# A four-layer graph network on one core: one-hots of layers 2 and 3 made during the propagation and kept in memory, another split of the columns, transforms moved

**Trace summary.** The page is one execution under the profiler, slowest core; times in us unless marked ns, Lnnn a source line. Parts: engine busy times, 40 slices in busy tenths (PEclk is TensorE's granted clock), DMA queues, the critical chain, the costliest instruction groups (busy, mean ns, idle before and its releaser), DMA issues.

```text
span 1309.3 us, 32535 instructions
## 1 busy us (share of the span) xinstructions
PE 964.5 (74%) x12016; PEld 728.9 (56%) x12016; DVE 995.7 (76%) x1271; ACT 571.3 (44%) x1383; POOL 638.2 (49%) x445
## 2 busy tenths in 40 slices
PE   3958457876899999999993467768761577657864
PEld 2645346776354444444542367768661577537864
DVE  7795978998455555565535699999997899748996
ACT  1322006666110101111011478778771689607894
POOL 1008888888888888888778889820000000000000
PEclk9978567556899999999995688898895799857898
DMA  8544114555122222222303378787745887407774
GB/s 162 115 105 97 26 26 135 183 183 170 28 81 69 79 71 74 79 68 79 64 2 107 99 273 280 259 294 259 271 141 232 338 299 284 178 0 241 281 296 146
DMA packets 73566, 202.20 MB, mean 154 GB/s; under 512 B 36667, under 2 KB 37467, under 8 KB 73509
## 3 DMA queue, kind: packets, MB, share of 16 engines
q1 hardware_dynamic: 57300, 186.25, 40.1%
q10 hardware_dynamic: 2465, 13.60, 4.7%
q0 software_dynamic: 13744, 1.59, 3.9%
HBM read 155.30 MB, written 45.63 MB: 153 GB/s over the span
## 4 chain that ended last, share of the span: by engine, by line
DVE 38%; PE 35%; issue 15%; DMA 7%; ACT 2%; DVEq 2%; SPq 0%; ACTq 0%
PE ps L1516 23%; DVE arena L890 4%; DVE arena L856 4%; DVE arena L844 3%; DMA base_room<-ohd_table 3%; DVE arena L865 2%; DVE hl_room L1045 2%; PE ps L1383 2%; DMA hl_room<-in_edge_attr_dram 2%; DVE arena L933 2%; PE ps L1340 2%; DVE arena L870 2%; PE ps L1370 2%; DVE h_room L870 2%; DVE base_room L1048 1%
## 5 line engine op out<-in xcount | busy, mean ns | idle before, releaser
L532 POOL DMA_INDIRECT w_table<-wpa,slot_i x425 | 632.9, 1489 | 219.5 <-issue 219.5
L1516 PE MATMUL ps<-arena,hl_room 125*128 125x500 f16 (+1 forms) x1750 | 343.7, 353 | 10.2 <-DVEq L1112 9.4
L1325 PE MATMUL ps<-arena 125*128 125x64 f16 (+1 forms) x3900 | 229.8, 211 | 79.6 <-ACT arena L572 54.6
L1516 PEld LDWEIGHTS ps<-arena,hl_room 125*128 125x128 f16 x1750 | 155.7, 97 | 171.1 <-DVEq L1111 9.5
L1325 PEld LDWEIGHTS ps<-arena 125*128 125x128 bf16 x3900 | 179.4, 103 | 84.9 <-ACT arena L572 51.8
L675 ACT ACTIVATE part_room<-ps 128x500 f16<-128x500 f32 (+1 forms) x70 | 38.0, 543 | 317.9 <-PE ps L1516 317.9
L1120 DVE SCALAR_TENSOR_TENSOR part_room<-ps,part_room 128x500 f16<-128x500 f32 (+1 forms) x70 | 43.6, 622 | 158.4 <-ACT part_room L675 158.4
L572 ACT ACTIVATE arena<-ps 128x384 f32<-128x384 f32 x325 | 130.3, 505 | 9.2 <-PE ps L1330 8.0
L1330 PE MATMUL ps<-arena 125*128 (+1 forms) x1300 | 132.3, 203 | 0.0
L598 ACT ACTIVATE arena<-ps,part_room 128x64 f32<-128x64 f32 x500 | 107.9, 340 | 25.2 <-PE ps L1325 16.4
L1340 PE MATMUL ps<-arena 128*128 128x128 f16 (+1 forms) x1326 | 94.3, 234 | 27.7 <-DVE arena L890 10.1
(11 more groups left out here) (254 smaller groups left out, 1459.8 us busy)
## 6 DMA issues: line engine op xcount, KB each, us to landing
hl_room<-slot_rows SPq DMA_DIRECT2D x49, 832.0 KB, 4.4
arena<-slot_rows SPq DMA_DIRECT2D x38, 832.0 KB, 7.6
arena<-ohd_table SPq DMA_DIRECT2D x26, 832.0 KB, 5.1
arena<-ohs_table SPq DMA_DIRECT2D x25, 832.0 KB, 6.0
base_room<-ohd_table SPq DMA_DIRECT2D x24, 832.0 KB, 5.9
hl_room<-in_edge_attr_dram ACTq DMA_DIRECT2D x17, 750.0 KB
ohs_table<-xs_room SPq DMA_DIRECT2D x25, 448.0 KB, 2.6
ohs_table<-xs_room SPq DMA_DIRECT2D x25, 384.0 KB
```

Of the source, the lines that this page charges most:

```text
L532: pool.indirect_dma_start(w_table, bass.IndirectOffsetOnAxis(slot_i[:, u:u + 1], 0), wpa[:, u], None).then_inc(S[f"w_out{g % 2}"], 16)
L1325: last = pe.matmul(ps[:, m % RING, o:o + b - a], slots[:, k * L:(k + 1) * L], rhs, start=(i == 0), stop=(i == 1))
L1516: last = pe.matmul(ps[:, c, 0:w], hl[0:P, u, s, :], adj[:, s, c * CH * P:c * CH * P + w], start=(s == 0), stop=(s == T - 1))
```

**Timings so far.**

| what | value |
|---|---|
| median time | 1315.68 us |
| profiled execution, its own time | 1311.07 us |
| its span | 1309.3 us |
| VectorE, TensorE, ScalarE busy | 76%, 74%, 44% |
| sort of the edges, three VectorE operations a tile | 1353 + 647 + 639 ns, 25 tiles |
| propagation, first to last long product in the chain | 332.62 to 683.6 us |
| in 450 to 500 us: TensorE, VectorE busy, clock, DMA share | 49.76, 29.18 us, 1.00, 0.26 |
| attention inputs: first turning to layer 1's first compare | 709.38 to 740.75 us |
| layer 2: sums of layer 1 applied, to its own sums | 997.13 to 1135.19 us |
| first turning behind layer 2 | 1139.69 us |
| layer 3: start of normalisation, to its sums | 1161.68 to 1296.52 us |

**Reference program.**

```python
def layer(x, f): return x + f(relu(layernorm(x)))

def L0(feat):                       # propagation, K = 10, ALPHA = 0.1
    norm = clip(deg, 1) ** -0.5
    for _ in range(K):
        agg = segment_sum(h[src] * norm[src], dst)
        h = (1 - ALPHA) * agg * norm + ALPHA * feat
def L1(h):                          # attention, 4 heads
    q, k, v = (h @ qT)[src], (h @ kT)[dst], (h @ vT)[dst]
    e = exp(clip(sum_per_head(q * k), -10, 10))
    return segment_sum(e / (segment_sum(e, src)[src] + 1e-8) * v, src)
def L2(h):
    neigh = segment_sum(h[src] * edge_weight[:, None], dst) / max(deg, 1)
    return h @ W_self.T + b_self + neigh @ W_neigh.T + b_neigh
def L3(h):
    pa = sigmoid(edge_attr @ ps_w.T)
    return segment_sum(pa * (h * cj)[src], dst) * ci
```

**Patch.**

- The gather's one-hots of layers 2 and 3 are compared once, in halves, in the propagation, and stored in a new table oht_table; each of both layers loads 25 tiles of it into four rooms.
- The scatter's one-hots of even tiles (13) are kept on chip through layers 2 and 3; odd ones are loaded. Before, the even tiles' rows of lane numbers were kept and all 25 scatter tables loaded.
- Column groups of layers 2 and 3 are 6, 6, 6, 8 instead of 8, 8, 5, 5; VectorE takes three groups (18 columns), ScalarE one (8). Two groups alternate between two banks.
- Layer 2's product with W_neigh is taken ahead of its gather, with that of W_self; scales that were found from data in each layer are now bounds of the weights, found at the start.
- The attention inputs are used straight from the product: ScalarE writes the rounded part, VectorE the low part.
- In the normalisations ahead of layers 1 to 3 ScalarE squares, in two halves.
- In the sort, TensorE's work on edge features stands in smaller pieces between the sort's tiles; hits are compared from a half-precision copy.
- In the adjacency ScalarE copies what VectorE copied; the diagonal part is added once at the end.
- The branches on the data's form are joined into one for each engine.

```diff
-        GROUPS = {"l1": [2] * (C // 2), "l2": [8, 8, 5, 5], "l3": [8, 8, 5, 5]}
-        BY_VEC, BY_ACT = 2, 2
+        GROUPS = {"l1": [2] * (C // 2), "l2": [6, 6, 6, 8], "l3": [6, 6, 6, 8]}
+        BY_VEC, BY_ACT = 3, 1
+        oht_table = nc.dram_tensor("oht_table", [T, P, 2 * CH2], BF16).ap()
+        oht = [cv([P, C * L], BF16) for _ in range(3)] + [hl_room[0:P, 0:CH2].bitcast(BF16)]
+        kept_ohd = cv([L, (T + 1) // 2, CP * OW * 2], BF16)
...
+                def turn_half(t, half):
+                    sp.wait_ge(S[f"turn_out{half}"], t * 16 + 16)
+                    sp.dma_start(turn_row[:, half], slot_rows[0, bass.ds(t * (C * L) + half * CH2, CH2)].partition_broadcast(L)).then_inc(S[f"turn_in{half}"], 16)
+                def keep_half(t, half):
+                    a = sum(KG[:half]) * OW
+                    sp.wait_ge(S["ohs_made"], t * 2 + (half + 1))
+                    sp.dma_start(ohs_table[...], ohs_words[half]).then_inc(S[f"ohs_out{half}"], 16)
+                    sp.wait_ge(S["turn_made"], t * 2 + (half + 1))
+                    sp.dma_start(oht_table[...], turn_row[0:P, half]).then_inc(S[f"turn_out{half}"], 16)
+                turn_half(0, 0)
+                with sp.Fori(0, T - 1) as t:
+                    turn_half(t, 1)
+                    keep_half(t, 0)
+                    turn_half(t + 1, 0)
+                    keep_half(t, 1)
...
+                def gather_one_hots(t, k):
+                    j, half = k // 2, k % 2
+                    vec.wait_ge(S[f"turn_in{half}"], (t + j) * 16 + 16)
+                    vec.tensor_scalar(turn_row[0:P, half], turn_row[0:P, half], lane[0:P, :], None, ALU.is_equal).then_inc(S["turn_made"], 1)
...
                             if more or k < 2 * T - STAGED * (K0 // 2 - 1):
                                 scatter_one_hots(i * (STAGED // 2), k)
+                                gather_one_hots(i * (STAGED // 2), k)
...
+            def load_one_hots(p):
+                def turned(d, q):
+                    sp.dma_start(oht[q], oht_table[bass.ds(d, 1)]...).then_inc(S[f"oht_in{q}"], 16)
+                def odd(d, q):
+                    sp.dma_start(odd_words[q // 2], ohd_table[bass.ds(d, 1)]...).then_inc(S[f"odd_in{q}"], 16)
+                def kept(k):
+                    sp.dma_start(kept_ohd[:, k], ohd_table[2 * k]).then_inc(S[f"kept{kept_part(k)}"], 16)
+                def body(d, q, on):
+                    if 0 in on and not (type(d) is int and d < 4):
+                        sp.wait_ge(S[p + "_gath"], (d - 1) * ng)
+                        turned(d, q)
+                    if 3 in on and q % 2 == 0 and not (type(d) is int and d < 8):
+                        sp.wait_ge(S[p + "_scat"], d - 4)
+                        odd(d - 3, (q + 1) % 4)
+                for d in range(3):
+                    turned(d, d)
+                if p == "l2":
+                    kept(0)
+                turned(3, 3)
+                odd(1, 1)
+                if p == "l2":
+                    for k in range(1, (T + 1) // 2):
+                        kept(k)
+                sp.wait_ge(S["h_ready"], 2 if p == "l2" else 3)
+                odd(3, 3)
+                tile_steps(sp, body, 9, 4)
...
                 def layer23(s, par, on, pair_no):
                     if 2 in on:
                         for m, n in enumerate(GROUPS[p][:BY_VEC]):
                             vec.tensor_tensor(msgf[:, par, c:c + n, :], ps[:, bank_of(m, q), 0:n * D]..., w..., ALU.mult)
-                    if 0 in on:
-                        ohT_of(s, par, 0, pair_no)
                     if 3 in on:
                         vec.tensor_tensor(msg2[:, 1 - par, :, D:], msgf[:, 1 - par], msg2[:, 1 - par, :, 0:D], ALU.subtract)
...
+            def low_qkv(t, n, b, made):
+                vec.wait_ge(S["high_made"], made)
+                return vec.tensor_tensor(parts[:, t:t + n, 1, :], ps[0:P, b, 0:n * 3 * D]..., parts[:, t:t + n, 0, :], ALU.subtract)
+            def self_and_low(t, n, b, made):
+                vec.tensor_tensor(xs[:, t:t + n, :], xs[:, t:t + n, :], both[:, :, 0:D], ALU.add)
+                return vec.tensor_tensor(parts2[:, t:t + n, 1, :], both[:, :, D:], parts2[:, t:t + n, 0, :], ALU.subtract)
...
-                fast(vec.tensor_reduce(top_r[0:P, 0:3], kvs[:, :, :]..., AX.XY, ALU.max, apply_absolute_value=True))
-                spread_top(P, 3, top[:, :], fast)
-                for i in range(3):
-                    low_part(i + 1, kvs[:, :, i * D:(i + 1) * D], top_r[0:P, i:i + 1], i * D, fast)
...
-                def finish(d, used):
-                    vec.tensor_copy(adj[:, T - 1, bass.ds(d * P, P)], ps[0:P, 6, 0:P])
-                    vec.tensor_copy(deg[:, bass.ds(d, 1)], ps[0:P, 7, 0:1])
-                    vec.tensor_tensor(here, here, ps[0:P, 6, P:2 * P], ALU.add)
+                vec.tensor_tensor(own, own, spill[:, 0:T - 1, :], ALU.add)
...
-        EA_BETWEEN = (52, 56, 60, 64)
+        EA_BETWEEN = (48, 50, 52, 54, 57, 59, 62, 64)
-                last = vec.tensor_scalar(hits[:, s, :], st, float(s), None, ALU.is_equal)
+                last = vec.tensor_scalar(hits[:, s, :], st_h, float(s), None, ALU.is_equal)
```

More of the change, by code:

```diff
@@ L288, in turn, with made_by @@
+        WAYS = "vavavav"
+        PLAN = []
+        for layer, per in (("l1", 2), ("l2", 4)):
+            turned = [(layer + "_h", WAYS[g], a, n) for g, (a, n) in enumerate(TURN)]
+            made = [[(layer + "_x", "v", t, min(per, a + n - t)) for t in range(a, a + n, per)] for a, n in TURN]
+            PLAN.append(turned[0])
+            for g in range(len(TURN)):
+                PLAN += turned[g + 1:g + 2] + made[g]
         def turn(g):
             return sum(p[1] == PLAN[g][1] for p in PLAN[:g + 1])
-        def fill(stage, emit):
+        def made_by(g):
+            return sum(p[0][2:] == "_x" for p in PLAN[:g + 1])
@@ L294, in fill @@
+        def fill(layer, emit_h, emit_x):
             for g, (name, owner, first, n) in enumerate(PLAN):
[L295 to L302, removed]
+                if name[:2] != layer:
+                    continue
+                if g >= len(BANKS):
+                    nc.tensor.wait_ge(S["taken_" + PLAN[g - len(BANKS)][1]], turn(g - len(BANKS)))
+                if name == layer + "_x":
+                    h = PLAN.index(next(p for p in PLAN if p[0] == layer + "_h" and p[2] <= first < p[2] + p[3]))
+                    nc.tensor.wait_ge(S["taken_" + PLAN[h][1]], turn(h))
+                for k in range(n):
+                    last = (emit_x if name == layer + "_x" else emit_h)(first + k, k, BANKS[g % len(BANKS)])
+                last.then_inc(S["bank_full"], 1)
@@ L304, in take @@
+        def take(eng, me, layer, copy_h, use_x):
             for g, (name, owner, first, n) in enumerate(PLAN):
-                if name == stage and owner == me:
+                if name == layer + "_h" and owner == me:
                     eng.wait_ge(S["bank_full"], g + 1)
[L307 to L312, removed]
+                    copy_h(first, n, BANKS[g % len(BANKS)]).then_inc(S["taken_" + me], 1)
+                if name == layer + "_x" and use_x is not None:
+                    eng.wait_ge(S["bank_full"], g + 1)
+                    if me == "v":
+                        use_x(first, n, BANKS[g % len(BANKS)], made_by(g)).then_inc(S["taken_v"], 1)
+                    else:
+                        use_x(first, n, BANKS[g % len(BANKS)]).then_inc(S["high_made"], 1)
@@ L372, in _, with load_rows, body @@
             way = path(sp)
[L374 to L380, removed]
+            def load_rows():
+                sp.sem_inc(S["l1_ohT"], ROOMS)
+                sp.sem_inc(S["l1_first"], ROOMS)
                 def row(room, tab, d):
                     return sp.dma_start(room, slot_rows[tab, bass.ds(d * (C * L), C * L)].partition_broadcast(L))
-                def body(d, par, on, pair_no):
-                    if 0 in on and p == "l1":
-                        for e, tab in enumerate(tables):
+                def body(d, par, on):
+                    if 0 in on:
+                        for e, tab in enumerate((1, 2)):
                             sp.wait_ge(S["l1_first" if e == 0 else "l1_ohT"], d + 1)
                             row(rows_l1[e][:, par], tab, d).then_inc(S[f"l1_row{e}{par}"], 16)
[L390 to L396, removed]
+                    if 4 in on:
                         sp.wait_ge(S["l1_scat"], d - 3)
@@ L410, in _, with store_out @@
+            def store_out():
+                sp.wait_ge(S["out_ready"], 1)
+                for a, b in SPLIT:
+                    sp.dma_start(out.rearrange("(t p) f -> p t f", p=P)[a:b], xs[a:b, :, :]).then_inc(S["out_in"], 16)
+                sp.wait_ge(S["out_in"], 32)
             with sp.If(way < 1):
@@ L446, in _ @@
                     sp.dma_start(g_table.rearrange("(t p) f -> p t f", p=P), h[:, :, :]).then_inc(S["table_in"], 16)
[L447 to L461, removed]
```

(161 more changed lines are left out.)

635 lines of the change are left out of this document (307 added, 328 removed).

**After the run.** Run time went up by 23.0%.

The changed kernel takes 1617.99 us (median of 10 runs, 1607.24 to 1636.06) against 1316.44 us before: a ratio of 1.230, 95% interval 1.225 to 1.234. The forecast was 1226 us.

The account below looks back on a forecast made before the run. Layers 2 and 3 were taken as bound tile by tile by VectorE, ScalarE and DMA, at 3.8 us; gains of 94 us less 4 lost in the propagation gave 90, so 1226 us, range 1200 to 1256.

Parts of the forecast that it names:

- The bytes stay the same, 1.25 MB a tile, the queues are full at 370 GB/s, 3.4 us a tile: Layers 2 and 3: DMA bound per tile, beside VectorE 3.5 and ScalarE 3.6 us; 3.8 us a tile expected.
- 17 and 20 were to be gained: Layer 2 gains 17 us (138 to 115 plus rounding as forecast); layer 3 gains 20 us, tiles and start waits.
- The propagation loses 4 us: Propagation: 50 compares of about half a us on VectorE, busy 29 of 50 us, and 42 MB traffic cost 4 us.
- The way to slower that the prediction named: Propagation: compare waits for its row, holding up TensorE's sums; over 2 us on 50 halves, 100 us, 1326 us; slower 0.06.
- 3.8 forecast: Layers 2 and 3: expected time a tile in us; layer 3 gains 0.55 us on each of 25 tiles.
- 20.6 for 20: Between layers 2 and 3: turned features, 22 us, go ahead of layer 2, where first loads are awaited anyway; 20 us gained.
- 18 were forecast: Ahead of the propagation: sort's TensorE waits cut smaller and hits in halves, 10 us; adjacency's fewer VectorE operations, 8 us.
- The sort's wait for TensorE: Sort: 7.9 us of waits for TensorE cut into smaller ones; with hits taking halves, 10 us gained.
- 50 tables at 360 GB/s, 115 us: Layer 2: moving 50 tables of 832 KB takes 115 us against 138 before; 17 us gained.
- 16 us were forecast: Attention inputs: reduction, its spreading and three low parts go, products used as they come; 31 us become 15.

Follow-up runs that it names:

- 120 + 5: Changed kernel, table of 125 rows, each store and load of it cut into one transfer of 120 partitions and one of 5: 1336.31 us (one run).

**Why the prediction was wrong.**

**The main cause.** The changed kernel takes 1618 us and not 1226 because the one new table has 125 rows a tile, and each of its 50 stores and 50 loads is carried by five of the sixteen DMA engines. A lone load of it shows a DMA share of 31.3%, 129 GB/s and five packets in flight. With the same table at 128 rows the kernel took 1252.9 us, 365 less. With its transfers of 126 rows it took 1304.5. In the kernel before, the rows that it spreads over the partitions sent to 125 instead of 128 made 1620.3 us out of 1316.

The Trainium skill, "DMA: Bandwidth & Descriptors", section on why a DMA increments its semaphore by 16, states the rule: a transfer issued this way runs on the largest number of engines up to 16 that divides the size of the slowest dimension of both sides. By that rule 125 rows get 5, 126 get 14, 120 get 15, 128 get 16. The traces agree: in stretches of layers 2 and 3 the number of packets most often in flight was 5 with 125 rows, 14 with 126, 15 with 120 + 5 and 16 with 128.

**"The bytes stay the same, 1.25 MB a tile, the queues are full at 370 GB/s, 3.4 us a tile": the step that failed.** The bytes did stay. The 370 GB/s (292 at a share of 0.78) came from transfers of 128 rows on 16 engines, and I carried it over to a table of another row count without asking how its rows are dealt out. By hand: on each of the five engines a tile of layer 2 or 3 now puts 25 packets of the new table and 4 of the odd scatter table (every second tile loads one), 29, where 128 rows put 8 and 4. At 0.26 us a packet (0.313 x 16 x 10 us / 194 packets over 2 KB, from the lone load) that is an estimate of 7.5 us a tile, and 8.0 were measured. The other eleven engines had only the 4. The 128-row loads issued among them, which took 5.9 us before, took 27: as I read it, their share on the five engines lands last. Layer 2 lost 112 us and layer 3 81, where 17 and 20 were to be gained.

**"The propagation loses 4 us": it lost 178.** The way to slower that the prediction named, that the compare waits in VectorE's order for its loaded row and holds up the sums that TensorE needs, is what happened: the compare waited 225 us in all. It was priced at 100 us, and slower in all was given a chance of 0.06; the sum itself had VectorE's busy time and 4 us, and no term for the landing of a store. Other stores landed in 2.6 us before (448 KB of 128 rows). These took 7 to 10 us on the five engines, and a half-table came every 10.5 us. With the table's stores at 128 rows a smaller loss remained: the propagation took 387.1 us, against 363.3 with the stores left out and 366.4 before. SyncE waits for each store's landing before it issues the load into the same room, so that a half takes 6.5 us (about 5.2 to land, the rest to issue), while the propagation of before leaves 5.9 us for one (35.2 us an iteration, six halves). What the prediction counted, VectorE's time, cost nothing: with the stores left out and all 34 us of compares in place the propagation was no longer than before.

**What was right, read from the kernel with the table at 128 rows (1252.9 us), where those transfers hide it least.** Layer 3 fell by 19.2 us (20 forecast). From the first to the last of its 25 subtractions a tile took 3.85 us on average (3.8 forecast, 4.30 before), which gives 11 us, and the stretch ahead of the first one fell from 27.5 to 19.3 us. The first tiles took 3.6 us each, which is what VectorE's operations add up to (three products of 0.552 us and a subtraction of 1.882). The later ones took about 4.1, with TensorE busy for 52.4 of 55 us: there the limit had moved to TensorE, which the sum had not listed. What lies between layer 2 and the next normalisation fell from 26.5 to 5.9 us, 20.6 for 20.

**Mis-sized, with the same kernel.** Everything ahead of the propagation gave 29.4 us where 18 were forecast. The sort's wait for TensorE, which went from 7.9 to 0.6 us, is a part of it; no run takes the rest apart. Layer 2 gave 5.9 us where 17 were forecast, for the wrong reason: it was sized as 50 tables at 360 GB/s, 115 us, but its chain of waits has no transfer in it, TensorE makes up 73 of its 137 us there, and the queues moved 369 to 381 GB/s in its first 74 us and 178 in its last 33. Its 25 tiles took 3.85 us each (4.21 before), 9 us less in all. What stands ahead of the first subtraction, where the turned features now are (16 us of its chain), did not shrink: 40.6 us for 37.8. In all, the profile of this kernel is 62 us shorter than that of the kernel before, not 90. That its time still falls within the predicted 1200 to 1256 us is in part luck: the 11 us too many ahead of the propagation make up for some of what layer 2, the attention inputs and the propagation miss.

**The attention inputs: mis-sized.** 16 us were forecast, and with the table at 128 rows 7.8 came, with the normalisation and layer 1 together. The extra passes over the products (a reduction, its spreading, three low parts) did go. But turning h (transposing its tiles) and multiplying it now alternate on TensorE, and its granted clock stays low. Stretches of the kernel before (turning, then products), and behind them of the one with 128 rows (us busy of PE, PEld, DVE, ACT and POOL, clock, DMA share, GB/s):

```profile
709.30:715.20 5.90, 5.42 (x25) 4.24 (x25) 2.29 (x4) 1.73 (x3) 4.68 (x5) 0.51 0.08 4
715.20:723.80 8.60, 8.39 (x50) 8.09 (x50) 3.46 (x7) 2.90 (x7) 7.06 (x6) 1.00 0.09 2
```

```profile
699.00:712.00 13.00, 12.75 (x43) 9.92 (x44) 4.17 (x8) 3.96 (x8) 10.26 (x10) 0.50 0.09 3
712.00:725.00 13.00, 11.09 (x34) 8.67 (x32) 5.97 (x11) 3.99 (x9) 10.26 (x10) 0.50 0.08 2
```

Before, the 50 products ran at a granted clock of 1.00, the 2.4 GHz level, in 8.4 us, 325 ns each. Changed, they run at 0.50, the 1.2 GHz level, and take 542 ns each (18.2 us busy in all, read in the changed kernel as it was first measured, where the clock was 0.50 as well), 10 us more. That the alternation keeps the clock low is how I read it; it was not tried alone.

**What to carry to other kernels.**

When a change adds a transfer, look at its row count and not only at its bytes: find in the trace a lone transfer of that shape and read the share of the DMA engines that it keeps busy; 31% is five of sixteen, and the count of packets in flight confirms it. Rows that nobody reads are cheap: three more of 125 gave 365 us. And one slow shape holds up the other transfers on its queue (27 us for 5.9), so the transfer that the chain of waits names (a table of 128 rows, here) need not be the one at fault.

**What the runs showed of the hardware that I had not expected.**

- The same kernel with the same work took 1618 us with transfers of 125 partitions, 1336 with 120 + 5, 1304 with 126 and 1253 with 128.
- With 120 + 5 and 126 rows the engines are over 90% busy at about 230 GB/s in layer 3, and a packet of a row takes 0.45 and 0.41 us of an engine's time; with 128 rows it takes 0.29. The number of engines, 15 or 14, doesn't explain that, and no run here does.
- TensorE stayed at a granted clock of 0.50 through 26 us in which it was busy for 23.8.
